# Layer 1's out projection moved into the next image's first layer 0 pass

## The edit

The twelve matmuls of the out projection no longer stand at the end of the image (but for the last image). Those of the first 96 output channels come behind the spreads of C for states 0 and 1 of the next image; those of the last 96 come as two half pieces at states 2 and 5 of the next image's first pass. The copies are taken by half, the second residual addition moves from state 3 to state 9, the first from 3 to 4, the result has a buffer of its own, and the DMA queue waits for the new last product where it waited for the old one. To make place, the pieces of direction 0 move to other states: the dt product of tile 2 from state 2 of tile 0 to state 8, that of direction 1's tile 0 from state 5 of tile 1 to state 11, and the quarters of the x projection from (0,5), (0,8), (0,11), (1,2) to (0,11), (1,2), (1,5), (1,8), as (tile, state). These moves hold for every image, the first too.

```diff
--- before.py
+++ after.py
@@ -54,6 +54,10 @@
 
 
 QUARTERS = [(0, 5), (0, 8), (0, 11), (1, 2)]
+
+QUARTERS_FIRST = [(0, 11), (1, 2), (1, 5), (1, 8)]
+STEPS_FIRST = [8, 11, 2]
+OUTS_FIRST = [2, 5]
 GATES = {(0, 5): (0, 0), (0, 8): (0, 1), (0, 11): (1, 0), (1, 2): (1, 1), (1, 5): (2, 0), (1, 8): (2, 1)}
 
 
@@ -68,10 +72,14 @@
         return None
     i, j, n = UNITS[g]
     ahead = i * J + j + 2
-    if n == (5 if j == 1 else 2) and ahead < PASSES:
+    steps = STEPS_FIRST[j] if i == 0 else 5 if j == 1 else 2
+    quarters = QUARTERS_FIRST if i == 0 else QUARTERS
+    if n == steps and ahead < PASSES:
         return "dt", ahead // J, ahead % J
-    if i < K - 1 and (j, n) in QUARTERS:
-        return "xd", i + 1, QUARTERS.index((j, n))
+    if i < K - 1 and (j, n) in quarters:
+        return "xd", i + 1, quarters.index((j, n))
+    if (i, j) == (0, 0) and n in OUTS_FIRST:
+        return "out", 1, OUTS_FIRST.index(n)
     if i < K - 1 and j == 2 and n in (8, 11):
         return "rest", i + 1, int(n == 11)
     if i == K - 1 and (j, n) in GATES:
@@ -221,7 +229,7 @@
         xz = [room[0:CH, 27:29, :], room[0:CH, 7:9, :]]
         sq = room[:, 9:12, :]
         rs = [room[:, 13, :], room[:, 22, :]]
-        o2 = room[0:CH, 18:20, :]
+        o2 = [room[0:CH, 18:20, :], room[0:CH, 6:8, :]]
 
         bank = ctx.enter_context(nc.psum_tensor("bank", [P, 8, HT], F32))
 
@@ -327,11 +335,11 @@
                         c = POOLED.index((i, j, n))
                         if c == CROWS - 1 and b > 0:
 
-                            sp.wait_ge(S["mm"], at("mm", ("out", 1, 1), b - 1))
+                            sp.wait_ge(S["mm"], at("mm", ("out", 1, 1, 1), b - 1))
                         if c >= CROWS:
                             sp.wait_ge(S["weigh_pool"], at("weigh_pool", POOLED[c - CROWS], b))
                         spread_row(c_ring0[:, c % CROWS, :], i % 2, N + n, f"c_row{c % CROWS}", (i, j, n))
-                    if g == 12 and b > 0:
+                    if g == 16 and b > 0:
                         store_out(b - 1)
                     if g == 8:
                         load_wz(0)
@@ -536,7 +544,7 @@
                     before = i * J + j - 1
                     pe.wait_ge(S["ysum"], at("ysum", (before // J, before % J), b))
                 if g == 0 and b > 0:
-                    pe.wait_ge(S["ev"], at("ev", ("out", 1, 0), b - 1))
+                    pe.wait_ge(S["ev"], at("ev", ("out", 1, 0, 1), b - 1))
                 if n == 0 and i == 0:
                     pe.wait_ge(S["skip_diag"], at("skip_diag", j, b))
                 if n == 0:
@@ -563,6 +571,24 @@
             def put_off(g):
                 p = piece(g)
                 return p is not None and p[0] == "rest"
+
+            def project_out(b, c, h, banks, tiles=range(J)):
+                for j in tiles:
+                    pe.wait_ge(S["gat"], at("gat", (1, j), b))
+                    ins = nc.tensor.matmul(bank[0:CH, banks[h], :], wout[1][:, j, c * CH:(c + 1) * CH],
+                                           y[:, j, halves(h)], start=(j == 0), stop=(j == J - 1))
+                if tiles[-1] == J - 1:
+                    ins.then_inc(S["mm"], note("mm", ("out", 1, c, h)))
+
+            def project_out0(b, h, tiles=range(J)):
+                if h == 0 and tiles[0] == 0:
+                    pe.wait_ge(S["load_wout1"], at("load_wout1", 0, b))
+                project_out(b, 0, h, (YACC, YACC + 1), tiles)
+
+            def project_out1(b, h):
+                wait_free(h)
+                project_out(b, 1, h, WORK)
+                free[h] = ("ev", ("out", 1, 1, h), b)
 
             def scans0(b):
                 for g in range(len(UNITS) + 1):
@@ -577,10 +603,18 @@
                             dt_proj(b, 0, p[1], p[2])
                         elif p[0] == "rest":
                             remainders(b, p[1], p[2])
+                        elif p[0] == "out":
+                            if b > 0:
+                                project_out1(b - 1, p[2])
                         else:
                             gate_projection(b, 0, p[1], p[2])
                     if g < len(UNITS) and not by_pool(*UNITS[g]):
                         spread_c(b, *UNITS[g])
+                    if b > 0 and g == 0:
+                        project_out0(b - 1, 0)
+                        project_out0(b - 1, 1, (0,))
+                    elif b > 0 and g == 1:
+                        project_out0(b - 1, 1, (1, 2))
                     if g >= SUM_LAG and by_pool(*UNITS[g - SUM_LAG]):
                         sum_states(b, g - SUM_LAG)
 
@@ -685,17 +719,11 @@
                 ins.then_inc(S["mm"], note("mm", ("var", 1)))
                 if more:
                     head0(b + 1)
-                pe.wait_ge(S["load_wout1"], at("load_wout1", 0, b))
-                for c, banks in ((0, (YACC, YACC + 1)), (1, WORK)):
-                    if c == 1:
-                        wait_free(0, 1)
-                    for j in range(J):
-                        pe.wait_ge(S["gat"], at("gat", (1, j), b))
-                        for h in range(2):
-                            ins = nc.tensor.matmul(bank[0:CH, banks[h], :], wout[1][:, j, c * CH:(c + 1) * CH],
-                                                   y[:, j, halves(h)], start=(j == 0), stop=(j == J - 1))
-                    ins.then_inc(S["mm"], note("mm", ("out", 1, c)))
-                free[0] = free[1] = ("ev", ("out", 1, 1), b)
+                else:
+                    for h in range(2):
+                        project_out0(b, h)
+                    for h in range(2):
+                        project_out1(b, h)
 
             pe.wait_ge(loaded, 16 * LOADS)
             pe.wait_ge(setup, 9)
@@ -845,8 +873,9 @@
                         for h in range(2):
                             second_part(b, 0, h)
                             third_part(b, 0, h)
-                    if g in (1, 2) and b > 0:
-                        take_out1(b - 1, g - 1)
+                    if g == 1 and b > 0:
+                        for h in range(2):
+                            take_out1(b - 1, 0, h)
                     p = piece(g - 2)
                     if p and p[0] == "xd":
                         take_xd(b, 0, p[1], p[2])
@@ -857,6 +886,9 @@
                     elif p and p[0] == "rest":
                         second_part(b, p[1], p[2])
                         third_part(b, p[1], p[2])
+                    elif p and p[0] == "out":
+                        if b > 0:
+                            take_out1(b - 1, 1, p[2])
                     elif p:
                         take_dt(b, p[1], p[2])
 
@@ -972,8 +1004,9 @@
                 nc.scalar.activation(y[:, j, :], y[:, j, :], ACT.Identity, scale=lnw[:, l, j:j + 1],
                                      bias=lnb[:, l, j:j + 1]).then_inc(S["aff"], note("aff", (l, j)))
 
-            def take_out1(b, c):
-                take_pair(b, ("out", 1, c), o2[:, c, :], ((YACC, YACC + 1), WORK)[c], rows=CH)
+            def take_out1(b, c, h):
+                banks = ((YACC, YACC + 1), WORK)[c]
+                take(b, ("out", 1, c, h), o2[1][:, c, halves(h)], h, src=bank[0:CH, banks[h], :])
 
             def tail0(b):
                 squares(b, 0)
@@ -981,7 +1014,7 @@
                 for j in range(J):
                     affine(b, 0, j)
                 for c, banks in ((0, WORK), (1, SPARE)):
-                    take_pair(b, ("out", 0, c), o2[:, c, :], banks, rows=CH)
+                    take_pair(b, ("out", 0, c), o2[0][:, c, :], banks, rows=CH)
 
             def tail1(b):
                 more = b + 1 < images
@@ -1003,8 +1036,9 @@
                     head0(b + 1)
                 else:
                     affine(b, 1, 2)
-                    take_out1(b, 0)
-                    take_out1(b, 1)
+                    for c in range(2):
+                        for h in range(2):
+                            take_out1(b, c, h)
 
             act.wait_ge(loaded, 16 * LOADS)
             nc.scalar.activation(a0[:, :], a0[:, :], ACT.Exp).then_inc(exp_a, 1)
@@ -1210,8 +1244,6 @@
 
                 if g == 1 and b > 0:
                     dve.wait_ge(S["gat"], at("gat", (1, J - 1), b - 1))
-                if g == 4 and b > 0:
-                    dve.wait_ge(S["res"], at("res", (1, 1), b - 1))
                 nc.vector.tensor_tensor_scan(run(state0[:, g % STATES, :]), run(whole(DECAY0[g % 2])),
                                              run(source0[:, g % SOURCES, :]), 0.0, ALU.mult, ALU.add).then_inc(
                     S["scan"], note("scan", (i, j, n)))
@@ -1238,8 +1270,9 @@
                         i, j, n = UNITS[g]
                     if g > 0 and not by_pool(*UNITS[g - 1]):
                         weigh(b, g - 1)
-                    if g == 3 and b > 0:
+                    if g == 4 and b > 0:
                         residual(b - 1, 1, 0)
+                    if g == 9 and b > 0:
                         residual(b - 1, 1, 1)
 
```

(5 more changed lines are left out.)

## The computation

```python
# layer 0, per image: 8 scan directions, 384 channels, 16 states, 1024 steps
dA = exp(delta * A);  h = dA * h + (delta * u) * B      # one scan per state
y += (h * C) summed over the states                     # + D * u
y = layer_norm(y) * silu(z);  x = x + y @ W_out.T
# layer 1, per image: 4 directions, same sizes, one set of weights
log_decay = cumsum(delta * A);  h = exp(log_decay) * cumsum(dB_u / (exp(log_decay) + 1e-12))
y = layer_norm(sum over directions of (h * C) + D * u) * silu(z)
x = x + y @ W_out                                       # "the out projection" of layer 1
```

## The kernel as it stood

| | before |
|---|---|
| median of 3 timed runs | 15572.91 us (15564.98 to 15574.35) |
| the profiled execution | 15583.04 us, span 15581.2 us |
| busy: VectorE (DVE), GpSimd (POOL) | 94%, 89% |
| busy: TensorE (PE), ScalarE (ACT) | 83%, 57% |
| mean granted TensorE clock | 0.95 |
| DMA | 2473 MB, mean 159 GB/s |
| chain that ended last | POOL 50%, issue 17%, DVE 12%, PE 10%, DMA 8%, ACT 3% |

### One profiled run, no edit

The page is one execution under the profiler, slowest core; times in us unless marked ns, Lnnn a source line. Parts: engine busy times, 40 slices in busy tenths (PEclk is TensorE's granted clock), DMA queues, the critical chain, the costliest instruction groups (busy, mean ns, idle before and its releaser), DMA issues.

```text
span 15581.2 us, 128529 instructions
## 1 busy us (share of the span) xinstructions
PE 12948.9 (83%) x42656; PEld 7609.0 (49%) x42656; DVE 14579.4 (94%) x8593; ACT 8921.4 (57%) x8595; POOL 13826.0 (89%) x5892
## 2 busy tenths in 40 slices
PE   7887888878888788887888878888788887888878
PEld 4553355533555335553355533555335553355533
DVE  8998999989999899998999989999899998999988
ACT  4556755557555675556755567545675456754567
POOL 7997989979899788997889978899788997899978
PEclk9999999999999999999999999999999998999999
DMA  5662256622566225662256622566226662266622
GB/s 187 214 210 101 84 190 213 210 97 83 194 213 210 96 81 196 211 212 92 81 198 214 212 91 78 203 212 210 90 78 205 212 212 89 76 206 211 211 87 76
DMA packets 696922, 2473.08 MB, mean 159 GB/s; under 512 B 79292, under 2 KB 101064, under 8 KB 696264
## 3 DMA queue, kind: packets, MB, share of 16 engines
q1 hardware_dynamic: 696264, 2464.85, 45.9%
HBM read 2448.81 MB, written 15.73 MB: 158 GB/s over the span
## 4 chain that ended last, share of the span: by engine, by line
POOL 50%; issue 17%; DVE 12%; PE 10%; DMA 8%; ACT 3%; POOLq 0%; DVEq 0%; SPq 0%; ACTq 0%
POOL room L1046 26%; DMA room<-bc_rows 8%; POOL room L1089 7%; POOL room L1055 5%; POOL room L1081 4%; POOL room L1092 4%; DVE room L1281 3%; POOL room L1036 3%; PE bank L624 3%; DVE room L1215 2%; DVE room L1223 2%; PE bank L409 2%; DVE u L1172 1%; PE bank L559 1%; DVE room L1301 1%
## 5 line engine op out<-in xcount | busy, mean ns | idle before, releaser
L1046 POOL TENSOR_TENSOR room<-room 128x1024 f32<-128x1024 f32 x3072 | 7163.8, 2368 | 0.6
L1215 DVE TENSOR_TENSOR_SCAN room<-bank,room 128x1024 f32<-128x1024 f32 x3072 | 6929.3, 2275 | 71.0 <-POOL room L1046 67.3
L559 PE MATMUL bank<-room,identity 128*128 128x256 f32 x24576 | 5969.0, 389 | 186.0 <-DVE room L1223 185.6
L559 PEld LDWEIGHTS bank<-room,identity 128*128 128x128 f32 x24576 | 4745.8, 194 | 1312.5 <-DVE room L1223 267.1
L828 ACT ACTIVATE bank<-room,a 128x1024 f32<-128x1024 f32 x3072 | 3412.6, 1115 | 3150.4 <-DVE room L1215 3133.9
L624 PE MATMUL bank<-room,identity 128*128 128x512 f32 x6144 | 3012.6, 641 | 861.3 <-DVE room L1301 725.7
L1281 DVE TENSOR_TENSOR_SCAN room<-bank,room 128x1024 f32<-128x1024 f32 x1536 | 3430.8, 2273 | 54.2 <-POOL room L1089 32.6
L1223 DVE TENSOR_TENSOR room<-room,bank 128x1024 f32<-128x1024 f32 x2304 | 2758.0, 1197 | 354.8 <-PE bank L528 341.8
L624 PEld LDWEIGHTS bank<-room,identity 128*128 128x128 f32 x6144 | 1205.2, 204 | 2668.6 <-issue 1257.6
L1089 POOL TENSOR_TENSOR room<-room 128x1024 f32<-128x1024 f32 x768 | 2225.8, 2922 | 55.2 <-ACT room L911 25.7
L528 PE MATMUL bank<-parts,pick_row 96*128 96x512 bf16 x4608 | 1387.8, 382 | 824.7 <-DVE room L1223 719.8
(11 more groups left out here) (117 smaller groups left out, 8948.0 us busy)
## 6 DMA issues: line engine op xcount, KB each, us to landing
room<-bc_rows SPq DMA_DIRECT2D x4608, 512.0 KB, 4.5
wx<-in_w_x SPq DMA_DIRECT2D x65, 162.0 KB
bc_rows<-xdbl SPq DMA_DIRECT2D x72, 128.0 KB, 5.3
pictures<-in_x SPq DMA_DIRECT2D x8, 768.0 KB, 11.4
out_x<-pictures SPq DMA_DIRECT2D x8, 768.0 KB, 7.3
win<-in_w_in SPq DMA_DIRECT2D x16, 288.0 KB, 6.1
room<-in_w_in SPq DMA_DIRECT2D x16, 288.0 KB, 5.2
room<-in_w_out SPq DMA_DIRECT2D x16, 288.0 KB, 5.8
```

Source lines behind the costliest of these rows:

```text
L559: ins = nc.tensor.matmul(dst[line][part], identity[:, :], src[line][part], start=False, stop=(n == N - 1 and line == 1))
L1046: nc.gpsimd.tensor_tensor(source0[:, g % SOURCES, :], du0[:, j, :], b_ring0[:, g % BROWS, :], ALU.mult).then_inc(S["source"], note("source ...
L1215: nc.vector.tensor_tensor_scan(run(state0[:, g % STATES, :]), run(whole(DECAY0[g % 2])), run(source0[:, g % SOURCES, :]), 0.0, ALU.mult, A ...
```

## Timing with the edit

Change in run time: +0.54%.

The changed kernel takes 15,654.17 us (median of 4 runs, 15,643.0 to 15,657.79) against 15,568.94 us before: 85 us slower, ratio 1.0054 with a 95% interval of 1.0037 to 1.0071. The profiled execution took 15,650.57 us.

A forecast was written before the change was run, and what follows sets the result against it. VectorE and GpSimd were taken to run almost without a gap inside a layer 0 pass, so a late B row 9 costs time: 7 x 5.5 + 12, about 50 us, gives 15,622 us, range 15,575 to 15,665.

The forecast's parts named there:

- this chain: Row queue, state 8: dt product only after weighing 7, then weight loads 0.8, row 4.5, source 2.3 us; source 9 near 2046.6.
- The gain at the image's start: Spread of C for state 0 goes ahead at about 2005; scan 2 and GpSimd's weighing start some 4.8 us earlier.
- the sum: Whole kernel: seven images at say 5.5 us plus 12 for the first, about 50 us slower.
- The lateness of source 9: GpSimd in a layer 0 pass: source 9 starts near 2046.6 for 2038.18, 8.4 us late.
- The lateness of scan 9: VectorE: scan 9 starts near 2048.9 for 2045.56, 3.3 us late, the earlier gain being already counted.
- The lead that the forecast set against the loss: Image's start: scan 2 some 4.8 us earlier, already counted in scan 9's 3.3 us lateness.
- The first image was to lose 10 to 15 us: First image: nothing to gain at its start, so it loses 10 to 15 us, entered as 12 in the total.
- the other images: Seven images after the first: each loses 3.3 to 8.4 us, say 5.5, as GpSimd can win back part.
- The side that was argued against: B row 9's delay hidden by slack in both engines over following passes, 4.8 us per image stay: about 15,550 us.

## Afterwards

### Why the kernel became slower, and where the prediction was right or wrong

**The main cause is the row queue.** The DMA queue runs a program of its own, in order. At state 8 of the first pass it waits for the dt product of tile 2 before it loads the weights of direction 2, and B rows 9 and later stand behind that wait. The change moved this product from state 2 to state 8, so it is done only after weighing 7, and row 9, which used to be asked for 12 us ahead of its use, was asked for 11.2 us after GpSimd had run out of work (second image, 2059.90 against 2048.69), and its source started another 6.1 us later. GpSimd's idle time for rows rose from 0.6 to 130.9 us. With only the pieces of direction 0 moved, and the out projection left in its place, the kernel took 15,659.73 us, 94 us over before; with the queue's wait put at state 4 of tile 1 besides, it took 15,579.36 us. The prediction named exactly this chain (product late, queue blocked, row 9 and source 9 late, the first image hit as well), and it holds. By the Trainium skill, "DMA: Bandwidth & Descriptors", section "Rules for kernel authors", a DMA is to be issued early and waited for late, so that its fixed cost overlaps compute; the trace agrees, 0.6 us of idle time where that is kept and 130.9 us where it isn't.

**A second wait of the queue stood in front of the first, and the prediction does not name it.** The C row of state 8 goes into the slot that holds layer 1's output weights, and so waits for the last half of the out projection, which the change puts at state 5. The prediction counted only the later of the two waits. In the changed kernel the later one does decide, but it hides a loss of the same kind: with the wait for the dt product out of the way the kernel still took 15,600.22 us, 35 us over before, and GpSimd idled 80.7 us for rows. Only with the C row asked for behind B row 11 as well was it 15,561.94 us, level with before (ratio 0.9998, 0.9988 to 1.0007). So putting the first wait later brought 54 us, and putting the second later as well another 38 us. The second alone was not tried; as the wait for the dt product ended 9 us behind it (2059.05 against 2050.20 us in the second image), it would not have freed row 9 by itself.

**The gain at the image's start was sized well where it was looked at.** The prediction had scan 2 start 4.8 us earlier, since ScalarE copies the first halves before decay 2; it was 5.2 us in most images, with 7.36 us idle for that decay in the second. The spread of C for state 0 went ahead at 2004.7 us by the count of the kernel before, where about 2005 was forecast, and VectorE's wait before the first weighing fell from 15.86 to 3.23 us.

**The size was too small: about 50 us was the sum, 85 us were measured.** 15,622 us was forecast and 15,654.17 us measured. The mechanism was right, and these terms were off.
- The lateness of source 9 was put at 8.4 us and came to 9.6 to 11.2 us in the seven images. A row was taken at the median of 4.5 us from issue to landing, but in the second image source 9 started 6.1 us after row 9 was asked for. Another 1.2 us is scan 8, which ended at 2039.2 us by the old count where near 2038 was put: the weighing of state 6 had waited 0.77 us for its spread, which TensorE makes behind the half of the out projection at state 5.
- The lateness of scan 9 was put at 3.3 us and came to 4.6 to 6.2 us. The second residual, moved to state 9, was not charged at all: before, it was paid ahead of scan 4. It took 3.38 us in the second image, and scan 10 was 9.5 us late there. By scan 10 the seven images were 7.9 to 9.5 us late. The lead that the forecast set against the loss was partly an unpaid bill.
- The first image was to lose 10 to 15 us. By scan 10 it was 10.4 us late, as forecast, but its last scan of layer 0 was 18.0 us late. What came between stands in steps of 1 to 2 us at single scans, where TensorE's granted clock was low in one trace and not, or not as long, in the other: at scan 133 it was 0.84 from 503 to 514 us, and 1.00 at the same place before (490 to 501 us). The forecast had no term for this, and in the trace before the clock fell less often in the first image (9 times from scan 12 on) than in any other (14 or 15 times). So this term had the right size as far as the queue goes; the rest is how the clock happened to fall in the two traces.
- By their last scan the other images had lost 3.3 to 10.3 us, 7.3 on average, where 5.5 were forecast (the same steps of the clock stand in these images too), so 18.0 + 7 x 7.3 = 69 us, about the 67.6 us by which the two spans differ. The times differ by 85 us, within an interval of 58 to 111 us: the profiled execution before was 14 us above the median of its kernel, the one after 4 us below.

**The side that was argued against did not come about.** It had slack in both engines hide the late row and leave the 4.8 us. GpSimd did win back a part (in the third image it was 9.7 us late at source 9 and 6.5 us at the last source of layer 0), but in no image all of it. And even with both waits of the queue put later the kernel was only 4 us faster than before. The move of the out projection was worth more than that by itself: with both waits put later the kernel is 17 us faster than the one that has only the moved pieces and the late wait for the dt product.

Doubling the lead at the start gave nothing more. With both waits put later and ScalarE's copies placed behind decay 2, scan 2 was 12.6 us early instead of 5.3, but the kernel took 15,559.54 us against 15,561.94: decay 3 stands on ScalarE behind the same copies and the softplus of tile 1 in either order, and scan 3 waited 5.94 us for it.

What stays open: whether the moved pieces cost anything by themselves once the queue's wait is put later. The times say 14 us, at the edge of the interval; the traces show nothing of it beyond the first image, whose lateness is for the most part the granted clock's.

### What to carry to other kernels

When a piece of work moves later, look for every wait on its semaphore, the DMA queue's above all: the queue is in order, and a wait for a load that nobody needs yet stops the rows behind it that somebody needs at once. Put waits that guard far-off loads behind the urgent ones, and take all waits in series in one look, since the last one hides the others. When an instruction is put later, its time is still owed: count the lead only past the point where both orders have done the same work.

### What was not expected of the hardware

- The residual addition on VectorE (96x1024, both inputs in SBUF) took 1.22 us as its median and 3.38 us in the second image of the changed kernel, where GpSimd was at a source at the same time. Before the change the two residuals of this image took 4.86 us together, beside GpSimd as well. The Trainium skill, "SBUF — State Buffer", section "SBUF: two separate sides", has VectorE with two SBUF inputs and a reading GpSimd share one port pair, as an exclusive lock that the one that starts first holds for its whole instruction; the trace agrees, the 2.16 us of excess being less than one source of 2.37 us.
- A B row landed 4.5 us after its issue as the median of the whole run, but rows were slower when the queue had been stopped and then asked for several at a time. The transfers of the changed kernel from 2045 to 2070 us (count, KB each, median us to landing):

```profile
room<-bc_rows SPq DMA_DIRECT2D x7, 512.0 KB, 6.8
```

Row 9 of the second image landed 5.9 us after its issue, where before it took 4.3 us, so here a stopped queue cost more than the time for which it stood. Weight loads went out just ahead of it in both kernels, and it was the first of five rows in a burst; no run separates what made it slower.
- The wait for rows also cost TensorE its clock for a while. In the second image TensorE idled 12.63 us for a weighing, up to 2077.45 us, and its granted clock was 0.52 from 2069 to 2083 us, near the lower level of 1.2 GHz; at the same place before (2052 to 2066 us) it was 1.00, the upper level. With only the pieces moved there was such a stretch too (0.57 from 2072 to 2084 us), and with the queue's wait put later besides it was gone (1.00 from 2057 to 2071 us).
